# First projection weights of two transformer stages fetched sooner, and the residual laid out by two engines

**Profile.** How to read it: one execution, slowest core, us unless ns; L and a number is a source line. 1 busy time by engine, 2 the same in 40 slices (tenths; PEclk the granted TensorE clock), 3 DMA queues, 4 the chain that set the end, 5 groups by cost and what they waited for, 6 DMA issues and landing times. The chain is left out here.

```text
span 3813.1 us, 125062 instructions
## 1 busy us (share of the span) xinstructions
PE 3495.2 (92%) x52643; PEld 2413.2 (63%) x52653; DVE 2476.4 (65%) x5535; ACT 2286.5 (60%) x4664; POOL 1780.5 (47%) x1846
## 2 busy tenths in 40 slices
PE   7996999999799997999999999999999996878886
PEld 4664555545466664677777777777777774846664
DVE  4446445520566655777778778787787775468885
ACT  2323655532455554777777777777777775457775
POOL 2003000000121125677777777777777773177773
PEclk9997999999799998999999999999999996989997
DMA  1000000010000002221221222221221120121000
GB/s 27 2 3 25 1 1 1 1 32 1 8 2 2 2 2 63 76 50 47 77 49 49 76 50 50 77 50 48 78 50 48 49 51 22 31 78 24 22 21 21
DMA packets 156331, 130.10 MB, mean 34 GB/s; under 512 B 53592, under 2 KB 146304, under 8 KB 154880
## 3 DMA queue, kind: packets, MB, share of 16 engines
q1 hardware_dynamic: 155776, 122.09, 12.4%
HBM read 31.93 MB, written 3.54 MB: 9 GB/s over the span
## 5 line engine op out<-in xcount | busy, mean ns | idle before, releaser
L1072 PE MATMUL t_wa<-t_w_qkv,t_resid 128*128 128x512 f32 x1152 | 585.7, 609 | 22.1 <-DMA t_scales<-in_L_ffn_k_scale 18.9
L1027 POOL TENSOR_TENSOR t_ra<-t_ra,t_rb 128x512 f32<-128x512 f32 x192 | 244.3, 1272 | 190.0 <-DVE t_rb L1352 190.0
L1334 DVE TENSOR_REDUCE t_ssq<-t_sq 128x8 f32<-128x512 f32 x384 | 260.7, 679 | 60.2 <-ACT t_sq L1223 60.2
L1223 ACT ACTIVATE t_sq<-t_wa 128x512 f32<-128x512 f32 x384 | 226.8, 591 | 106.4 <-PE t_wa L1072 106.4
L3109 DVE TENSOR_REDUCE a_nmax<-a_A 128x2 f32<-128x1024 f32 (+3 forms) x256 | 206.1, 822 | 126.6 <-PE a_A L3007 124.3
L1389 DVE TENSOR_REDUCE t_nmax<-t_S 128x8 f32<-128x512 f32 x192 | 132.0, 688 | 194.7 <-PE t_S L1094 194.7
L1072 PEld LDWEIGHTS t_wa<-t_w_qkv,t_resid 128*128 128x128 f32 x1152 | 188.2, 197 | 109.7 <-issue 94.4
L1110 PEld LDWEIGHTS t_T<-ident,t_ra 128*128 128x128 f32 x1536 | 182.3, 141 | 111.4 <-issue 102.7
L3102 POOL TENSOR_SCALAR_AFFINE_SELECT a_pt<-a_pt 128x512 f32<-128x512 f32 x128 | 80.0, 637 | 368.5 <-ACT a_pt L3082 368.5
L1024 POOL TENSOR_TENSOR t_ra<-t_ra,t_rb 128x512 f32<-128x512 f32 x192 | 244.4, 1273 | 15.1
L3082 ACT ACTIVATE a_pt<-a_B 128x512 f32<-128x512 f32 (+1 forms) x384 | 176.6, 528 | 118.1 <-PE a_B L3018 118.1
(11 more groups left out here) (506 smaller groups left out, 9878.0 us busy)
## 6 DMA issues: line engine op xcount, KB each, us to landing
t_vw<-t_vn SPq DMA_DIRECT2D x768, 66.0 KB, 2.0
t_vw<-t_vn SPq DMA_DIRECT2D x672, 33.0 KB, 2.3
t_w_qkv<-in_L_ffn_Wqkv SPq DMA_DIRECT2D x6, 1536.0 KB, 6.7
t_v<-t_vn SPq DMA_DIRECT2D x56, 132.0 KB, 3.0
t_vw<-t_nothing SPq DMA_DIRECT2D x96, 33.0 KB, 2.3
t_w_o<-in_L_ffn_Wo SPq DMA_DIRECT2D x6, 512.0 KB
f_h<-t_L_ffn_h_w SPq DMA_DIRECT2D x2, 1024.0 KB, 7.5
t_w<-in_L_ffn_W SPq DMA_DIRECT2D x6, 341.0 KB
```

What stands on the lines that cost most here:

```text
L1027: pool.tensor_tensor(ra[:, ahead % 2, 0], ra[:, ahead % 2, 0], rb[:, ahead % 2, 0], ALU.add).then_inc(q_added.sem, 1)
L1072: pe.matmul(bank, resid[:, b, lo:lo + P], w_qkv[:, l % 2, at:at + 512], start=True, stop=True).then_inc(wa_up.sem, 1)
L1223: act.activation(sq[:, r].rearrange("p h d -> p (h d)"), wa[:, WA[kind], :], ACT.Square).then_inc(squared.sem, 1)
L1334: v.tensor_reduce(ssq[:, n % 2, 8 * r:8 * r + 8, 0], sq[:, r], X, ALU.add).then_inc(summed.sem, 1)
```

**Old kernel.**

| | us |
|---|---|
| time, median of 3 runs (lowest to highest) | 3813.13 (3812.32 to 3815.06) |
| time of the profiled execution, and its span | 3814.89, 3813.1 |
| PE, DVE, ACT, POOL busy, share of the span | 92%, 65%, 60%, 47% |
| L2 transformer: PE idle before its first projection | 18.95 |
| L3 transformer: PE idle before its first projection | 26.72 |
| first `w_qkv`, issue to landing: L2 (1,536 KB), L3 (768 KB) | 6.5, 4.8 |
| rotary table `base`, 512 KB, issue to landing: L2, L3 | 7.9, 6.1 |
| copy of 64 x 2048 `resid` at the end of the L2 stage, VectorE beside ScalarE | 1.23, 1.91 |

**Task.**

```python
x = L0_attn_x
...
xn = _layernorm(x, axis=-1)
s = _L3_attn_ref(xn, L3_attn_A, ...)       # state-space scan, gate, layer norm
g = _silu(_L3_ffn_ref(xn, L3_ffn_wqkv, L3_ffn_q_scale, L3_ffn_k_scale, L3_ffn_wo, ...))
x = x + s * g
...
def _layer(x, wqkv, qs, ksc, wo, lg, lb, w1, b1, w2, b2):
    h = shift_token(x)                     # second half of the columns moved down by one row
    q, k, v = jnp.split(h @ wqkv, 3, axis=-1)
    q = l2norm(q) * qs
    k = l2norm(k) * ksc
    q, k = rotary_xpos(q, k)
    o = local_attention(q, k, v)
    x = x + o @ wo
    h = shift_token(x)
    ...                                    # layer norm, gated feed-forward with w1, b1, w2, b2
    return x + h @ w2 + b2
```

**Change tried.** In the L2 transformer the loads of the first layer are issued at the start of the stage instead of behind all seven clearings of GpSimd; from `w_o` on they stand behind the first three clearings. ScalarE waits for the clearings only ahead of its first copy of `v`. In the L3 transformer `w_qkv` and the scales of the first layer get tensors that live from the `between` stage of that layer on, and are fetched there, behind the attention's own fetches on SyncE's queue; at the entry `base` and `mask` are now the first loads. In both transformers the shifted half of `resid` is copied by VectorE, no longer by ScalarE as the second of its two copies.

```diff
-def transformer(nc, g, dram, name, depth, heads, window, hid, wqkv, qs, ks, wo, ln_g, ln_b, w1, b1, w2, b2):
+def transformer(nc, g, dram, feed, name, depth, heads, window, hid, wqkv, qs, ks, wo, ln_g, ln_b, w1, b1, w2, b2):
...
-    with Stage(nc, name) as st:
-        w_qkv = st.sb("w_qkv", [P, 2, 3 * INNER])
+    with Stage(nc, name, feed.sems) as st:
+        w_first, scales = feed.weights
+        w_qkv = [w_first, st.sb("w_qkv", [P, 3 * INNER])]
...
-        scales = st.sb("scales", [P, 2, 2, HD])
...
         def qkv_ready(l):
-            return qkv_in[l % 2], 3 * 16 * (l // 2 + 1)
+            return (feed.loaded, 3 * 16) if l == 0 else (qkv_in[l % 2], 3 * 16 * ((l + 1) // 2))
...
@@ -349,12 +349,13 @@
                     z = l % 2
                     sem = w_in[z]
                     full = (NH - 1) if HL < P else NH
-                    sp.dma_start(w_qkv[:, z, :], wqkv[l]).then_inc(qkv_in[z], 16)
-                    sp.dma_start(scales[:, z, 0, :], qs[l:l + 1].to_broadcast([P, HD])).then_inc(qkv_in[z], 16)
-                    sp.dma_start(scales[:, z, 1, :], ks[l:l + 1].to_broadcast([P, HD])).then_inc(qkv_in[z], 16)
                     if l == 0:
                         sp.dma_start(base[:, :, :, :], dram[f"c_rot{window}"]).then_inc(c_in, 16)
                         sp.dma_start(mask[:, :, :], dram[f"c_bmask{window}"]).then_inc(c_in, 16)
+                    if l:
+                        sp.dma_start(w_qkv[z][:, :], wqkv[l]).then_inc(qkv_in[z], 16)
+                        sp.dma_start(scales[:, z, 0, :], qs[l:l + 1].to_broadcast([P, HD])).then_inc(qkv_in[z], 16)
+                        sp.dma_start(scales[:, z, 1, :], ks[l:l + 1].to_broadcast([P, HD])).then_inc(qkv_in[z], 16)
                     sp.dma_start(w_o[:, z, :, :], wo[l].rearrange("(c p) n -> p c n", p=P)).then_inc(sem, 16)
...
-                    pe.matmul(bank, resid[:, b, lo:lo + P], w_qkv[:, l % 2, at:at + 512], start=True, stop=True).then_inc(wa_up.sem, 1)
+                    pe.matmul(bank, resid[:, b, lo:lo + P], w_qkv[l % 2][:, at:at + 512], start=True, stop=True).then_inc(wa_up.sem, 1)
...
@@ -587,7 +588,6 @@
             @block.scalar
             def _(act):
                 act.activation(resid[0:64, :, 0:SEQ], xnT[0:64, :].rearrange("p (b s) -> p b s", b=BATCH), ACT.Copy).then_inc(resid_in, 1)
-                act.activation(resid[64:P, :, 1:SEQ + 1], xnT[64:P, :].rearrange("p (b s) -> p b s", b=BATCH), ACT.Copy).then_inc(resid_in, 1)
                 act.wait_ge(zeroed, 4)
...
             @block.vector
             def _(v):
                 v.memset(resid[64:P, :, 0:1], 0.0).then_inc(resid_in, 1)
+                v.tensor_copy(resid[64:P, :, 1:SEQ + 1], xnT[64:P, :].rearrange("p (b s) -> p b s", b=BATCH)).then_inc(resid_in, 1)
                 v.wait_ge(c_in, 2 * 16)
...
@@ -950,6 +951,8 @@
                     if l == 0:
                         sp.dma_start(base[:, :, :, :], dram[f"c_rot{W}"]).then_inc(c_in, 16)
                         sp.dma_start(mask[:, :, :], dram[f"c_rmask{W}"]).then_inc(c_in, 16)
+                    if l == 0:
+                        sp.wait_ge(zeroed, 3)
                     sp.dma_start(w_o[:, z, :, :], wo[l].rearrange("(c p) n -> p c n", p=P)).then_inc(sem, 16)
...
+                load(0)
                 sp.wait_ge(zeroed, 7)
-                load(0)
...
             @block.scalar
             def _(act):
                 act.activation(resid[0:64, :, 0:SEQ], xnT[0:64, :].rearrange("p (b s) -> p b s", b=BATCH), ACT.Copy).then_inc(resid_in, 1)
-                act.activation(resid[64:P, :, 1:SEQ + 1], xnT[64:P, :].rearrange("p (b s) -> p b s", b=BATCH), ACT.Copy).then_inc(resid_in, 1)
-                act.wait_ge(zeroed, 7)
...
                 def copy_v(n):
+                    if n == 0:
+                        act.wait_ge(zeroed, 7)
                     act.wait_ge(wa_up.sem, wa_up.at(wa_job["v", n]))
...
             @block.vector
             def _(v):
                 v.memset(resid[64:P, :, 0:1], 0.0).then_inc(resid_in, 1)
+                v.tensor_copy(resid[64:P, :, 1:SEQ + 1], xnT[64:P, :].rearrange("p (b s) -> p b s", b=BATCH)).then_inc(resid_in, 1)
                 v.memset(ssq[:, :, :, 1], 1e-24).then_inc(limits, 1)
                 v.wait_ge(limits, 1)
                 v.wait_ge(c_in, 2 * 16)
...
+def feed3(feed, d):
+    return transformer_feed(feed, d, 3 * 512, 64, "L3_ffn_wqkv", "L3_ffn_q_scale", "L3_ffn_k_scale")
+
+
+def transformer_feed(feed, d, inner3, window, wqkv, qs, ks):
+    w_qkv = feed.sb("w_qkv", [P, inner3])
+    scales = feed.sb("scales", [P, 2, 2, 64])
+    feed.weights = [w_qkv, scales]
+
+    def issue(sp):
+        sp.dma_start(w_qkv[:, :], d[wqkv][0]).then_inc(feed.loaded, 16)
+        sp.dma_start(scales[:, 0, 0, :], d[qs][0:1].to_broadcast([P, 64])).then_inc(feed.loaded, 16)
+        sp.dma_start(scales[:, 0, 1, :], d[ks][0:1].to_broadcast([P, 64])).then_inc(feed.loaded, 16)
+
+    return issue
...
-        for layer in range(4):
+        for layer in range(3):
             with Early(nc, f"w{layer}") as early:
-                issue, prepare = (fetch0, fetch1, fetch2, fetch3)[layer](early, dram)
+                issue, prepare = (fetch0, fetch1, fetch2)[layer](early, dram)
                 between(nc, g, f"norm{layer}", layer > 0, None, issue, prepare)
                 ATTENTION[layer](nc, g, dram, early)
                 if layer == 0:
                     ffn0(nc, g, early)
             if layer > 0:
                 FFN[layer](nc, g, dram)
+        with Early(nc, "f3") as feed:
+            feeding = feed3(feed, dram)
+            with Early(nc, "w3") as early:
+                fetching, prepare = fetch3(early, dram)
+
+                def issue(sp):
+                    fetching(sp)
+                    feeding(sp)
+
+                between(nc, g, "norm3", True, None, issue, prepare)
+                attention3(nc, g, dram, early)
+            ffn3(nc, g, dram, feed)
         between(nc, g, "end", True, out)
...
+def ffn3(nc, g, d, feed):
```

More of the change, by code:

```diff
@@ L3835, in ffn2 @@
                 d["L2_ffn_ln_g"], d["L2_ffn_ln_b"], d["L2_ffn_W1"], d["L2_ffn_b1"], d["L2_ffn_W2"], d["L2_ffn_b2"])
-def ffn3(nc, g, d):
-    transformer(nc, g, d, "t3", 2, 8, 64, 341, d["L3_ffn_wqkv"], d["L3_ffn_q_scale"], d["L3_ffn_k_scale"], d["L3_ffn_wo"],
+def ffn3(nc, g, d, feed):
+    transformer(nc, g, d, feed, "t3", 2, 8, 64, 341, d["L3_ffn_wqkv"], d["L3_ffn_q_scale"], d["L3_ffn_k_scale"], d["L3_ffn_wo"],
                 d["L3_ffn_ln_g"], d["L3_ffn_ln_b"], d["L3_ffn_w1"], d["L3_ffn_b1"], d["L3_ffn_w2"], d["L3_ffn_b2"])
-ATTENTION = [attention0, attention1, attention2, attention3]
-FFN = [ffn0, ffn1, ffn2, ffn3]
+ATTENTION = [attention0, attention1, attention2]
+FFN = [ffn0, ffn1, ffn2]
 def rotary_table(window):
```

**Forecast.** The prediction took both entries to be bound by the loads that end last, not by TensorE. Gains of 7.2 us (L2) and 3.3 us (L3) summed to 10.5 us, giving 3802.6; it predicted 3802.7 us, range 3798.5 to 3807.5.

**Effect.** The edit hardly moved the run time (-0.32%).

The changed kernel took 3796.68 us (median of 12 runs, 3791.05 to 3807.43). The kernel before, run beside it, took 3809.49 us (12 runs, 3797.64 to 3816.25), less than the 3813.13 us of its first three runs. The medians are 12.8 us apart; the ratio, which is not the quotient of the two medians, is 0.9968 with a 95% interval of 0.9956 to 0.9979, so the changed kernel is 8 to 17 us faster. The profiled execution took 3807.43 us with a span of 3805.7 us. Engine totals hardly moved; the page of the changed kernel has

A forecast was written before the change was run, and what follows sets the result against it.

The forecast's parts named there:

- its main term: Entry of L2: first loads issued at about 1452.0 instead of 1459.23, moving projection and tables forward by 7.2 us.
- the level that the sum starts from: Starting time of the kernel before, 3813.1 us, from which the forecast took 10.5 us.
- The forecast's rival: Steady steps of L2: moved transfers and buffer addresses add 0.1 us to each of 192, 19 us, giving 3822; slower: chance 0.04.
- The L3 entry: Entry of L3: base and mask issued 1.35 us sooner with less queued ahead; tables bind and move by about 3.3 us.
- placed the early fetch in the attention, at no cost: Early fetch for L3: falls into a long idle stretch of SyncE's queue in the attention and costs nothing.
- The residual on two engines: Both entries: ScalarE's freed copy is worth nothing further; in L2 the residual is ready by about 1454, stage start 1452.02.
- the 4.5 of the forecast: Entry of L3: the projections gain 4.5 us, more than the 3.3 us of the tables.

**Why the prediction missed its range, although its direction and its main term held.**

The forecast was 3802.7 us with a range of 3798.5 to 3807.5, from 3813.1 us less 10.5 us, of which 7.2 us were for the entry of L2 and 3.3 us for that of L3. The changed kernel took 3796.7 us, so the range missed it by 1.8 us, although the direction was right and the ratio of the forecast, 0.9972, lies inside the measured interval of 0.9956 to 0.9979. What the change gains comes from loads that land sooner at the two entries: the first output step came 7.2 us sooner behind the start of L2 and 2.8 us sooner behind that of L3, 10.0 us in all.

**The step that failed: the level that the sum starts from, and with it the width of the range.** The forecast took 10.5 us from the median of three runs that lay within 3 us of each other, and set a range 9 us wide about it. Twelve runs of the same kernel, these three among them, lie between 3797.64 and 3816.25 us, with the median at 3809.49; the other nine have 3807.73, and four later sets of it 3807.15 to 3811.98. The starting level was thus 3.6 us too high. From 3809.49 the same 10.5 us give 3799.0 us, which lies in the range. The changed kernel scatters as widely, 3791.05 to 3807.43. The rest of the distance, 2.3 us, is within what one kernel's median moves between two sets of runs: the changed kernel repeated on another chip took 3800.01 us, ratio 0.9978, which is inside the forecast range. Four timed sets hold both parts of the change, two of them with both copies of the residual on ScalarE: their medians lie 12.8, 7.1, 6.5 and 9.4 us below those of the kernel before beside them, 9.0 us on average. So the 10.5 us agree with what the change is worth over several sets, and the 12.8 us of the first one lie at the upper end of the scatter between sets.

**What the scatter is.** It lies in stages that no edit touched, and a part of it goes with TensorE's granted clock. The table gives the span from the first to the last output step of L2, beside the time within it for which the trace shows the clock at the lower of its two levels (1.2 of 2.4 GHz). Each line is one profiled execution. "L2 part alone" has only the earlier loads of L2, "L3 part alone" only the early fetch, "copies on ScalarE" all but the division of the residual, "clearings held" is the changed kernel with GpSimd's large clearings behind the residual, and "delayed entry" the changed kernel with 20 us of small transfers ahead of L2's first load:

| kernel | at 1.2 GHz, us | span, us |
|---|---|---|
| L2 part alone, again | 3.4 | 1677.5 |
| delayed entry | 6.5 | 1677.9 |
| L3 part alone | 6.8 | 1678.1 |
| L2 part alone | 10.2 | 1679.7 |
| changed, again | 11.1 | 1679.2 |
| before, again | 13.4 | 1676.7 |
| copies on ScalarE, again | 13.7 | 1680.7 |
| changed | 18.3 | 1686.1 |
| before | 21.2 | 1686.1 |
| clearings held | 21.8 | 1682.6 |
| copies on ScalarE | 23.9 | 1688.5 |

A line through these points loses about half a microsecond for each one at the low level, and single traces lie up to 4.3 us off it. The Trainium skill, "TensorE: Matmul & The Clock Gate", Part 1, says that how many matmuls run cold, which is at the lower level, differs between runs of the same kernel; these traces agree, with 3.4 to 23.9 us at the low level in this stage. The spans lie up to 12 us apart, 9.4 us of it between two traces of the kernel before alone (1686.1 and 1676.7). The timed runs, each of which has its mean granted clock on record, show the same: of 29 runs of the kernel before in one set, the six with a clock of 0.960 or less have a median of 3814.1 us and the seven with 0.963 or more 3804.3 us. In the profile of the changed kernel the same thing hid part of the gain: L2 began 3.8 us later than before, with 51.2 us at the low level between 956 us and the start of L2 against 42.0 us before; a second trace of the kernel before had 51.2 us there too. The 3.8 us lost there, 10.0 us gained at the entries and 1.4 us less in the steady part of L3 (393.6 against 394.9 us) make up the 7.4 us between the two spans, to within 0.2 us.

**The main cause of the gain, confirmed: the loads at the two entries end sooner, and at L2 the time is shown to pass to the end.** With the first loads of L2 issued at the start of the stage and no longer behind 7.2 us of clearings, the first projection came 8.69 us behind the start instead of 15.92 and the first output step 30.2 us instead of 37.4. Seven traces with this part, apart from the one with the added delay, have 30.2 to 30.9 us there, three without it 37.4 to 38.0 us. The forecast said 7.2 us and it was 7.2. With 20.2 us of added delay in this entry the kernel took 3822.48 us (four runs), 22.5 us more than the changed kernel beside it, with a steady span of 1677.9 us, among the shortest. So the entry counts in full, within the scatter. The forecast's rival, that the moved transfers disturb the steady steps by 0.1 us each, 19 us in all, is refuted: L2's steady steps took 1677.5 to 1688.5 us with the earlier loads and 1676.7 to 1686.1 without. A disturbance of a few us in all would not show in these spans.

**The L3 entry: the mechanism right, its term too big in the profiled run.** The forecast had the rotary tables of L3, which wait for `base` and the mask, bind the entry, and 3.3 us gained there; `w_qkv` and the scales, which had been loaded ahead of them, were fetched sooner. The tables did wait for the mask, and gained 2.1 us in the profiled run (7.87 to 5.77 us behind the start). `base` did land as early as estimated: 4.0 us behind its issue instead of 6.1, and the issue itself was 1.35 us sooner. What failed in this term is that the mask was taken to land close behind `base`, as the 0.4 us of before: it landed 1.7 us behind it. The DMA views around that entry (KB of one, us from issue to landing), of the kernel before and then of the changed one:

```profile
t_base<-c_rot SPq DMA_DIRECT2D x1, 512.0 KB, 6.1
...
t_mask<-c_bmask SPq DMA_DIRECT2D x1, 64.0 KB, 6.0
```

```profile
t_base<-c_rot SPq DMA_DIRECT2D x1, 512.0 KB, 4.0
...
t_mask<-c_bmask SPq DMA_DIRECT2D x1, 64.0 KB, 5.3
```

Over the seven traces with the early fetch the tables start at 4.4, 4.5, 4.5, 5.5, 5.6, 5.8 or 5.9 us, against 7.7 to 7.9 in the four without it. In the first three the mask took 4.0 us from issue to landing and the tables gained 3.4 us, which is the forecast's figure; in the other four it took 5.1 to 5.4 us. In these four, one of SyncE's DMA instructions behind the mask took 0.9 to 1.3 us where it takes 0.4 to 0.5 in the three, so the two go together; what causes either was not tested. At the first output step it matters less: 27.0 to 27.6 us in the six without the added delay, 28.5 in that one, against 29.7 to 30.5 us in the four without the fetch. The means, 27.3 and 30.1, are 2.8 us apart.

The forecast also placed the early fetch in the attention, at no cost. The place was wrong: in the profiled run it was issued at 3211.19 us and landed 4.3 us later, 7.6 us ahead of the attention, in the stage of gating and layer norm before it. From VectorE's last copy of L2 to the attention it took 29.1 to 29.6 us with the fetch and 29.2 to 29.6 without, and the attention 110.1 to 112.7 and 110.8 to 111.8. So no cost is seen, and one of about 1 us is not excluded.

**The residual on two engines: worth nothing that could be measured, as forecast, but not for the reason given.** The shifted half of `resid` went from ScalarE to VectorE, and the forecast had `resid` ready about 2 us behind the start of L2. VectorE's copy took 8.10 us there and 2.77 in L3, since GpSimd's clearings ran at the same time. With the large clearings held back it took 1.46 and 1.22 us. That is also why the first projection of L3 gained 3.5 us and not the 4.5 of the forecast; with the clearings held back it gained 4.6. In L2 the copy ended 0.4 us before the first projection; a little more and it would have eaten the gain. With ScalarE making both copies the first projection of L2 came at 8.7 to 8.8 us, the same, and the times were 3802.07 and 3797.77 us in two sets against 3796.68 and 3800.01 with the division: once slower, once faster. In L3 the division brings the first projection from 3.9 to 3.0 us, but the tables, which the rotation needs, come later than either, at 4.4 to 5.9 us.

**What stays open.** Timed sets of one kernel differ by more than their intervals let expect: the L2 part alone gave 0.9995 (0.9985 to 1.0004) and then 0.9976 (0.9965 to 0.9986), both copies on ScalarE 0.9984 and then 0.9973, and the L3 part alone, in a single set, 1.0000 (0.9989 to 1.0011) where its 3 us are 0.9992. The kernel before against itself gave 0.9996. To the first output step all traces with a part of the change agree within 1.6 us, and so do those without it, so the sets differ elsewhere. The clock does not settle it: the eleven runs of the L2 part alone in its first set had a mean clock of 0.962 and the kernel before beside them 0.9615, and still they gained only 1.9 us by the ratio. The 12.8 us of the first comparison are therefore best read as the 10 us of the entries and 2.8 us of scatter. The gain of the L3 part rests on its entry in the traces; no timed set shows it by itself.

**What to carry to other kernels.**

At the entry of a stage, list what each engine waits for and what ended last; clearings that don't touch the loaded tensors shouldn't stand ahead of the loads in the program, and a transfer that can be issued in an idle stretch of an earlier stage leaves the queue to those that can't. Read what such an edit is worth from the stage's own start to its first output, in several traces, since a gain of 10 us in 3,800 is smaller than the scatter of single runs, which comes from stages that were not touched. Take the range of a forecast from many runs of the kernel before, not from three that happened to agree.

**What the runs showed of the hardware.**

VectorE's float32 copy in on-chip memory and GpSimd's clearings did not run side by side in these traces, and the loser may wait for more than one instruction. In L2 the copy stood until the last of the seven clearings was over, 7.0 us, and then ran for about 1.1 us; in L3 it came in behind the first clearing, and then the next one stood (1.62 us for 0.54). With the large clearings held back the same copy took 1.46 and 1.22 us. The Trainium skill, "SBUF — State Buffer", under "Who interferes with whom", says that GpSimd and a VectorE copy in a two-port mode share an exclusive pair of ports, and that the second to start fully blocks until the first has finished. The runs agree on the blocking. ScalarE's copy of the same size took 1.91 us in all traces, with or without clearings beside it.

Twelve transfers of 32 KB, each awaited before the next was issued, took 20.0 us, 1.7 us from issue to issue.
